# A causal attention stage: the second-pass unit put first in each round, with its masks right behind its scores

## The chip, the core and the metric

The kernel runs on one core of a Trainium2 chip. The metric is the device time of one launch in microseconds, here the median of three runs. A profiled execution, taken by the hardware profiler, gives the trace that is read below.

## The reference

The kernel computes one macaron layer on x of 2 x 512 x 512 (batch, position, channel): half a feed-forward, causal attention, and half a feed-forward again, each on a layer-normalised copy of x and added to x.

```python
x = x + 0.5 * ffn(layernorm(x))        # rms norm, gate and up 512 -> 1792, silu, down
x = x + attention(layernorm(x))
x = x + 0.5 * ffn(layernorm(x))        # the same weights

def attention(x):                      # 32 heads of 16
    q, k, v = split(clip(x @ w_qkv.T, -8, 8))
    q, k = layernorm(q) * q_w + q_b, layernorm(k) * k_w + k_b
    scores = q @ k.T / 4 + slope[head] * (k_pos - q_pos)      # only k_pos <= q_pos
    return softmax(scores) @ v @ w_out.T
```

## The kernel before

Everything stays in SBUF but the normalised q and k, which go through a DRAM tensor (`stacks`) to be laid out by heads. The two feed-forwards and the projections split each operand in a high and a low part and form three products (`product`, lines 1047 to 1052). They are untouched by the change.

**Attention.** The 2 x 32 heads are taken in 16 groups G of four heads (two values of e, which sit at the partitions 0 and 64, and two of j). A *quad* is the q and k of two groups; its eight DMAs (`load_quad`, L429) fill one of three rings, `ring[Q % 3]`. A group is passed twice. In the *first pass* (units A, `first_scores` L1214, `mask_first`) TensorE forms scores with the queries on the partitions, adds the causal mask by small bf16 products (`causal`, L1240), and DVE takes the row maxima (`take_max`, L954 and L957). `shift` makes columns of them on DVE, `turn_shift` (L1269) transposes them on TensorE, `take_shift` (L715) copies them to `m_t` on ACT, and `load_shift` (four small DMAs on SP, L440) puts them into two rows of the ring, where they act as one more row of the contraction. In the *second pass* (units B, `second_scores` L1227, `mask_second`) TensorE forms the scores transposed, less the maximum; ACT takes the exponential (`exp`, L707) into one of four buffers `probs`, and `probs_v` (L1287) multiplies with v, which has a column of ones for the sums. The four head results of a group lie in one bank (PV, 6) at partitions 0, 32, 64 and 96, each from its own column group of the array (`tile_position=(0, 32 * s)`, s = 2j + e). `take_output` (ACT, L723), `turn_output` (L1300, into bank TB, 7) and `normalise_output` (DVE, L982, L985) finish a group.

Each pass of a group has five units (NU); a pair (block, j) in `UNITS_A` or `UNITS_B` is a block of 128 keys or queries of one j. In the second pass units 0 and 1 are 512 columns of one j each; units 2 and 3 are 384 and 128 columns, again of one j each; unit 4 has 256 columns of both.

**The order of the work** is written out by hand: in round s (`STEPS`, 18 of them) and sub-round i, TensorE does unit i of the first pass of group s and of the second pass of group s - 2. So a shift that is made in round s is wanted when round s + 1 begins. Six PSUM banks make three slots of two banks, dealt out in turn by `place_units`; a unit waits (`slot_free`) until the unit three placements earlier has been read: a first-pass unit by DVE (`max_taken`), a second-pass unit by ACT (`exp_done`), a projection by DVE (`x_updated`). TensorE's loop at the top of a sub-round reads:

```python
if s < NG:
    first_scores(s, i)
if s >= 2:
    second_scores(s - 2, i)
if s < NG:
    mask_first(s, i)
if s >= 2:
    mask_second(s - 2, i)
```

Behind that come V products in rounds 0 and 1 (`V_AT`), `turn_shift` in sub-round 1 (3 in round 1), a projection tile in rounds 12 to 15 (`project`, L1324 to L1331, of the first batch's output), late probs-times-V units 3 and 4 of the group before in sub-rounds 0 and 1 (`PV_LATE`), `turn_output` in 3, and probs-times-V units 0, 1 in 3 and 2 in 4 (`PV_AT`). In the rounds 11 to 14 a tile of attention output is transposed at the end (`attn_turn`, L1309). Rounds 16 and 17 have second-pass units only, and the normalisation and transposes for the second FFN.

SP issues all DMAs, in program order, each behind its own waits: in `attention_loads`, `write_staged` (L411, four DMAs a tile of 128 positions, to `stacks`) for the tiles 0 to 7, with quad 0 behind tile 3 and quad 1 behind tile 5, then in each round the shift and, behind the shift in rounds 1, 4, 6, ..., the next quad. ACT and DVE likewise go through their own lists in order.

Of the kernel before, what the change touches and what calls it, by code (L numbers as in the profile page):

```python
# [64 lines left out]
NU = 5  # L65
PV_AT = {3: (0, 1), 4: (2,)}
PV_LATE = {0: 3, 1: 4}
# [58 lines left out]
V_AT = {(0, 0): 3, (0, 2): 4, (0, 4): 5, (1, 0): 6, (1, 2): 7}  # L126


def place_units():

    slot, before, last, taken = {}, {}, {}, 0

    def place(unit, at):
        slot[unit], before[unit] = at, last.get(at)
        last[at] = unit

    for s in STEPS:
        for i in range(NU):
            if s < NG:
                place(("A", s, i), taken % 3)  # L140
                taken += 1
            if s >= 2:
                place(("B", s - 2, i), taken % 3 if s < NG else 1 + taken % 2)
                taken += 1
            if i == 1 and 0 <= s - 1 - FIRST_OUT < QT:
                place(("Y", 0, s - 1 - FIRST_OUT), taken % 3)
                taken += 1
    return slot, before, last
# [37 lines left out]
def build(nc, x_in, w_gu, w_down, w_qkv, w_out, ln_w, qk_norm, con, out):  # L186
    persistent = ExitStack()
    with persistent:
# [182 lines left out]
        def v_bank(t):  # L371

            return (4, 5, 0)[t] if t < 3 else 6 + t % 2
# [25 lines left out]
        def _(sp):  # L399
# [217 lines left out]
        def _(act):  # L617
# [160 lines left out]
        def _(dve):  # L778
# [166 lines left out]
            for t in range(3):  # L945
# [59 lines left out]
            for s in STEPS:  # L1005
                for i in range(NU):
# [4 lines left out]
                    if i == 2 and 0 <= s - 1 - FIRST_OUT < QT:  # L1011
# [35 lines left out]
        def _(pe):  # L1047
# [110 lines left out]
            def v_product(t):  # L1158
# [4 lines left out]
                elif t < 5:  # L1163
                    pe.wait_ge(z_taken, 2 * TILES - 1 + t % 2)
# [15 lines left out]
            for t in range(3):  # L1180
                v_product(t)
                turn_z(2 * TILES - 3 + t)
# [77 lines left out]
            def turn_shift(G):  # L1260

                pe.wait_ge(m_ready, G + 1)
                if G == 0:
                    pe.wait_ge(v_clipped, TILES)
# [7 lines left out]
            def probs_v(G, units):  # L1272
# [8 lines left out]
                for i in units:  # L1281
                    parts = segments(UNITS_B[i], False)
                    width = sum(w for _, _, _, w in parts)
                    for kc, j, col, w in parts:
                        for e in range(2):
                            s = 2 * j + e
                            last = nc.tensor.matmul(ps[32 * s:32 * s + VW, PV, kc * P:S], vext[:, b, kc, head_of(G, e, j), :],  # L1287
                                                    probs[:, (NU * G + i) % PROBS, e * width + col:e * width + col + w],
                                                    start=kc == 0, stop=i == NU - 1, skip_group_check=True,
                                                    tile_position=(0, 32 * s))  # L1290
# [46 lines left out]
            for s in STEPS:  # L1337
                for i in range(NU):
                    if s < NG:
                        first_scores(s, i)  # L1340
                    if s >= 2:
                        second_scores(s - 2, i)
                    if s < NG:
                        mask_first(s, i)
                    if s >= 2:
                        mask_second(s - 2, i)
                    if (s, i) in V_AT:
                        v_product(V_AT[s, i])
                    if (s, i) == (1, 4):
                        pe.wait_ge(v_clipped, TILES - 1)  # L1350
# [17 lines left out]
            for i in PV_LATE:  # L1368
                probs_v(NG - 1, (PV_LATE[i],))
# [68 lines left out]
```

## Time and profile before

| | before |
|---|---|
| median of 3 runs (lowest, highest) | 792.21 us (791.66, 792.69) |
| the profiled execution: its time | 792.61 us |
| its span | 790.7 us |
| TensorE busy | 743.4 us (94%) |
| weight loads busy | 558.1 us (71%) |
| DVE, ACT, POOL busy | 312.9 us (40%), 229.3 us (29%), 264.3 us (33%) |
| mean granted TensorE clock | 0.98 |
| DMA | 55.24 MB in all; the packets of SP's queue take 23.8% of 16 engines' span |

The span is what lies between the first and the last instruction of the profiled execution; its time has the launch around it. Times in the trace are counted from the span's start. Busy TensorE is not TensorE at its peak, as the ends of products are modelled and consecutive ones overlap: the distance from one start to the next is the better measure. The granted clock is 1.00 at 2.4 GHz and 0.50 at 1.2 GHz. A line such as L1227 is that of the kernel's file; an "idle before" in brackets is the time in which the engine had nothing to do ahead of that row, with what ended it.

### The profile page before, as it was taken

The page shows a single profiled execution, that of the slowest core. Times are in us where ns is not written, and L with a number is a line of the kernel's source. Part 1 is how long each engine was busy: PE and PEld are TensorE (multiplying, and loading weights), DVE is VectorE, ACT ScalarE, POOL GpSimd, SP SyncE. Part 2 cuts the span into 40 slices and gives each one's busy share as a digit, 9 for nine tenths or more (in the row PEclk, how much of TensorE's full clock was granted, in tenths as well). Part 3 has the DMA queues.
Part 4 walks back from the last instruction along what each step waited for, and adds up shares of the span by engine and source line. Part 5 has one row for each costly group of instructions (what it writes and reads, how often), then busy time and mean ns, then how long its engine had stood idle before and what let it go on. Part 6 is the DMA issues. An engine that isn't in the chain of part 4 may idle for free.

```text
span 790.7 us, 10792 instructions
## 1 busy us (share of the span) xinstructions
PE 743.4 (94%) x4346; PEld 558.1 (71%) x4346; DVE 312.9 (40%) x507; ACT 229.3 (29%) x364; POOL 264.3 (33%) x240
## 2 busy tenths in 40 slices
PE   3999999999999999859999988889999999999998
PEld 1788888888888888634444445546788888888886
DVE  6422121131155765546666655473631121131111
ACT  4421210112201366124555634375412210022200
POOL 4665630075455466000000200130365540075400
PEclk9999999999999999968999999999999999999999
DMA  7122200021222046660444440010022200021011
GB/s 269 51 81 80 94 27 0 1 80 55 92 77 84 1 140 158 199 189 10 90 91 92 90 113 20 2 42 1 27 80 80 93 27 1 0 80 55 14 53 54
DMA packets 19490, 55.24 MB, mean 70 GB/s; under 512 B 2736, under 2 KB 3248, under 8 KB 17712
## 3 DMA queue, kind: packets, MB, share of 16 engines
q1 hardware_dynamic: 19440, 54.54, 23.8%
q8 instruction: 35, 0.57, 0.3%
q14 instruction: 15, 0.12, 0.0%
HBM read 43.79 MB, written 11.80 MB: 70 GB/s over the span
## 4 chain that ended last, share of the span: by engine, by line
PE 89%; DVE 4%; issue 2%; DMA 2%; ACT 1%; POOL 1%; SPq 1%; ACTq 0%
PE ps L1050 22%; PE ps L1052 22%; PE ps L1051 22%; PE ps L1287 7%; PE ps L1227 4%; PE ps L1214 3%; DVE row_max L957 3%; PE ps L1240 3%; PE ps L1300 1%; PE ps L1324 1%; PE ps L1070 1%; PE ps L1325 1%; DMA x<-x_in 1%; PE ps L1331 1%; PE ps L1139 1%
## 5 line engine op out<-in xcount | busy, mean ns | idle before, releaser
L1050 PE MATMUL ps<-xt_hi,gu_hi 128*128 128x512 f32 x448 | 175.8, 392 | 0.4 <-issue 0.2
L1052 PE MATMUL ps<-xt_lo,gu_hi 128*128 128x512 f32 x448 | 175.3, 391 | 0.0
L1051 PE MATMUL ps<-xt_hi,gu_lo 128*128 128x512 f32 x448 | 174.6, 390 | 0.0
L558 POOL TENSOR_TENSOR act_lo<-act_f,act_hi 128x512 fp32r<-128x512 f32 x56 | 72.9, 1301 | 180.2 <-ACT act_hi L655 180.0
L880 DVE TENSOR_TENSOR act_f<-ps,silu_g 128x512 f32<-128x512 f32 x56 | 38.7, 691 | 222.7 <-PE ps L1052 134.7
L645 ACT ACTIVATE silu_g<-ps 128x512 f32<-128x512 f32 x56 | 33.5, 599 | 300.4 <-PE ps L1052 300.4
L707 ACT ACTIVATE probs<-ps 128x1024 f32<-128x1024 f32 x80 | 82.0, 1025 | 94.9 <-PE ps L1240 94.8
L542 POOL TENSOR_TENSOR gu_lo<-raw,gu_hi 128x1024 fp32r<-128x1024 f32 x28 | 69.4, 2479 | 111.2 <-ACT gu_hi L629 73.1
L957 DVE TENSOR_REDUCE row_max<-ps 128x2 f32<-128x768 f32 (+1 forms) x96 | 80.3, 866 | 57.8 <-PE ps L1240 57.8
L1050 PEld LDWEIGHTS ps<-xt_hi,gu_hi 128*128 128x128 f32 x448 | 84.1, 188 | 18.9 <-issue 1.7
L1051 PEld LDWEIGHTS ps<-xt_hi,gu_lo 128*128 128x128 f32 x448 | 84.1, 188 | 17.9
L1052 PEld LDWEIGHTS ps<-xt_lo,gu_hi 128*128 128x128 f32 x448 | 84.1, 188 | 18.0
L1051 PE MATMUL ps<-wd_hi,act_lo 128*128 128x512 f32 x224 | 88.1, 393 | 0.0
L1050 PE MATMUL ps<-wd_hi,act_hi 128*128 128x512 f32 x224 | 88.0, 393 | 0.0
L1052 PE MATMUL ps<-wd_lo,act_hi 128*128 128x512 f32 x224 | 87.3, 390 | 0.0
L869 DVE SCALAR_TENSOR_TENSOR x<-ps,x 128x512 f32<-128x512 f32 x40 | 27.6, 690 | 117.7 <-PE ps L1052 117.6
L1287 PE MATMUL ps<-probs,vext 128*17 128x384 f32 (+3 forms) x512 | 62.6, 464 | 0.1
L1227 PE MATMUL ps<-ring 54*128 54x512 f32 (+3 forms) x256 | 39.1, 364 | 18.7 <-DVE row_max L957 11.3
L1214 PE MATMUL ps<-ring 52*128 52x512 f32 (+3 forms) x256 | 41.2, 382 | 9.9 <-DVE x L869 7.3
L1214 PEld LDWEIGHTS ps<-ring 52*128 52x128 f32 x256 | 21.5, 195 | 39.3 <-issue 20.7
L1050 PEld LDWEIGHTS ps<-wd_hi,act_hi 128*128 128x128 f32 x224 | 42.0, 188 | 9.6
L1052 PEld LDWEIGHTS ps<-wd_lo,act_hi 128*128 128x128 f32 x224 | 42.1, 188 | 9.1
(104 smaller groups left out, 891.6 us busy)
## 6 DMA issues: line engine op xcount, KB each, us to landing
raw<-w_gu SPq DMA_DIRECT2D x28, 512.0 KB, 3.2
stacks<-staged SPq DMA_DIRECT2D x32, 256.0 KB
raw<-w_down SPq DMA_DIRECT2D x28, 256.0 KB, 2.6
ring<-stacks SPq DMA_DIRECT2D x16, 288.0 KB
ring<-stacks SPq DMA_DIRECT2D x16, 256.0 KB
raw<-w_qkv SPq DMA_DIRECT2D x6, 512.0 KB, 3.2
ring<-stacks SPq DMA_DIRECT2D x16, 176.0 KB
x<-x_in SPq DMA_DIRECT2D x8, 256.0 KB, 7.4
```

Source lines behind the costliest of these rows:

```text
L542: nc.gpsimd.tensor_tensor(lo, v, hi.bitcast(F32), ALU.subtract).then_inc(piece_lo, 1)
L558: nc.gpsimd.tensor_tensor(act_los[f][:, slot_of(c), at], act_fs[f][:, n % 2, :], act_his[f][:, slot_of(c), at].bitcast(F32), ALU.subtract) ...
L645: nc.scalar.activation(silu_gs[f][:, n % 2, :], ps[:, 2 * (n % 2), :], ACT.Silu).then_inc(silu_done, 1)
L707: nc.scalar.activation(probs[:, idx % PROBS, 0:2 * w].rearrange("p (e n) -> p e n", e=2), ps[:, bank:bank + 2, 0:w], ACT.Exp).then_inc(exp ...
L880: nc.vector.tensor_tensor(act_fs[f][:, n % 2, :], ps[:, 2 * (n % 2) + 1, :], silu_gs[f][:, n % 2, :], ALU.mult).then_inc(act_f_ready, 1)
L957: last = nc.vector.tensor_reduce(row_max[:, G % 2, :, j, qt], ps[:, bank:bank + 2, col:col + w], mybir.AxisListType.X, ALU.max)
L1050: nc.tensor.matmul(dst, w[0], v[0], start=first, stop=False)
L1051: nc.tensor.matmul(dst, w[1], v[0], start=False, stop=False)
L1052: return nc.tensor.matmul(dst, w[0], v[1], start=False, stop=last)
L1214: nc.tensor.matmul(ps[:, bank + e, col:col + w].rearrange("p (t n) -> p t n", n=P), ring[p][rows, 0, qt, block_of(G, j), :], ring[p][rows, ...
L1227: nc.tensor.matmul(ps[:, bank + e, col:col + w].rearrange("p (t n) -> p t n", n=P), ring[p][rows, 1, kc, block_of(G, j), :], ring[p][rows, ...
L1287: last = nc.tensor.matmul(ps[32 * s:32 * s + VW, PV, kc * P:S], vext[:, b, kc, head_of(G, e, j), :], probs[:, (NU * G + i) % PROBS, e * wi ...
```

## The change

In each sub-round the second-pass unit comes first, scores and then masks, and the first-pass unit behind it, in TensorE's loop and in `place_units`. `probs_v` sorts the products of its units by block, so that units 2 and 3 of a group, now in one call, alternate. `turn_output` goes to the head of sub-round 3, `take_output` to sub-round 0, the x update of the projection to sub-round 1. At the start, a fourth V product is made ahead of round 0, the first shift is turned in sub-round 1 of round 1, and SP's list changes: quad 1 goes ahead of the writes of tiles 4 and 5, the first shift ahead of those of tiles 6 and 7, quad 2 one round later. The core of the diff:

```diff
-PV_AT = {3: (0, 1), 4: (2,)}
-PV_LATE = {0: 3, 1: 4}
+PV_AT = {2: (0, 1), 4: (2, 3)}
-V_AT = {(0, 0): 3, (0, 2): 4, (0, 4): 5, (1, 0): 6, (1, 2): 7}
+V_FIRST = 4
+V_AT = {(0, 0): 4, (0, 2): 5, (0, 4): 6, (1, 1): 7}
...
+            if s >= 2:
+                place(("B", s - 2, i), taken % 3 if s < NG else 1 + taken % 2)
+                taken += 1
             if s < NG:
                 place(("A", s, i), taken % 3)
-                taken += 1
-            if s >= 2:
-                place(("B", s - 2, i), taken % 3 if s < NG else 1 + taken % 2)
                 taken += 1
...
-            return (4, 5, 0)[t] if t < 3 else 6 + t % 2
+            return (4, 5, 0)[t] if t < 3 else 6 + (t + 1) % 2
...
-                for t in range(TILES):
+                for t in range(QT):
                     write_staged(t)
-                    if t in (3, 5):
-                        load_quad(t // 2 - 1)
+                load_quad(0)
+                load_quad(1)
+                write_staged(QT)
+                write_staged(QT + 1)
                 for s in range(1, NG + 1):
                     load_shift(s - 1)
                     if s == 1:
+                        write_staged(QT + 2)
+                        write_staged(QT + 3)
+                    if s == 2:
                         load_quad(2)
...
-                    if i == (3 if s == 1 else 1) and 0 <= s - 1 < NG:
+                    if i == 1 and 1 <= s <= NG:
                         take_shift(s - 1)
-                    if i == 2 and s >= 3:
+                    if i == 0 and s >= 3:
                         take_output(s - 3)
...
-                    if i == 2 and 0 <= s - 1 - FIRST_OUT < QT:
+                    if i == 1 and 0 <= s - 1 - FIRST_OUT < QT:
                         attn_added(0, s - 1 - FIRST_OUT)
...
-                for i in units:
-                    parts = segments(UNITS_B[i], False)
-                    width = sum(w for _, _, _, w in parts)
-                    for kc, j, col, w in parts:
+                parts = [(i, part) for i in units for part in segments(UNITS_B[i], False)]
+                for i, (kc, j, col, w) in sorted(parts, key=lambda p: p[1][0]):
+                    width = sum(part[3] for part in segments(UNITS_B[i], False))
...
             for s in STEPS:
                 for i in range(NU):
+                    if i == 3 and s >= 3:
+                        turn_output(s - 3)
+                    if s >= 2:
+                        second_scores(s - 2, i)
+                        mask_second(s - 2, i)
                     if s < NG:
                         first_scores(s, i)
-                    if s >= 2:
-                        second_scores(s - 2, i)
-                    if s < NG:
                         mask_first(s, i)
-                    if s >= 2:
-                        mask_second(s - 2, i)
+                    if i == 1 and 1 <= s <= NG:
+                        turn_shift(s - 1)
                     if (s, i) in V_AT:
                         v_product(V_AT[s, i])
...
-                    if i == (3 if s == 1 else 1) and 0 <= s - 1 < NG:
-                        turn_shift(s - 1)
+                    if i == 0 and s >= 3:
+                        probs_v(s - 3, (NU - 1,))
...
-                    if i in PV_LATE and s >= 3:
-                        probs_v(s - 3, (PV_LATE[i],))
-                    if i == 3 and s >= 3:
-                        turn_output(s - 3)
```

What is left out fits waits and lists to this: the V products ahead of round 0 and their clips run to `V_FIRST`, the fourth waits for `z_taken` 15 and the fifth for 16, the first `turn_shift` waits for seven clipped V tiles in place of eight, the warm-up products for eight in place of seven, and behind the last round one `probs_v` call is left in place of two.

## Rows read from the trace of the kernel before

**Rows 1.** The profile page, part 4: the chain that ended last, by engine.

```profile
PE 89%; DVE 4%; issue 2%; DMA 2%; ACT 1%; POOL 1%; SPq 1%; ACTq 0%
```

**Rows 2.** TensorE's timeline at the start: start us, us, line, out<-in, count, [idle before].

```profile
318.71 0.49 PE L1214 MATMUL ps<-ring 52*128 52x512 f32 x2 [2.58 <-issue]
...
327.72 0.50 PE L1214 MATMUL ps<-ring 52*128 52x384 f32 x4
328.21 0.48 PE L1214 MATMUL ps<-ring 52*128 52x256 f32 x4
...
328.80 0.51 PE L1050 MATMUL ps<-v_hi,xt_hi 128*128 128x512 f32 x1
...
349.41 0.80 PE L1227 MATMUL ps<-ring 54*128 54x512 f32 x2 [7.42 <-DMA ring<-m_t]
```

**Rows 3.** The same, of the rounds with a projection and the end of attention.

```profile
457.35 0.66 PE L1309 MATMUL ps<-ident,attn 128*128 128x128 f32 x4
457.94 0.50 PE L1214 MATMUL ps<-ring 52*128 52x512 f32 x2
...
461.33 0.45 PE L1324 MATMUL ps<-wo_hi,at_hi 128*128 128x512 f32 x1
...
464.28 0.62 PE L1287 MATMUL ps<-probs,vext 128*17 128x256 f32 x8
...
467.79 0.50 PE L1214 MATMUL ps<-ring 52*128 52x384 f32 x4 [1.82 <-DVE x L869]
...
522.25 0.50 PE L1227 MATMUL ps<-ring 54*128 54x512 f32 x2
...
541.39 0.50 PE L1050 MATMUL ps<-xt_hi,gu_hi 128*128 128x512 f32 x1
```

**Rows 4.** The same, of round 4, a steady one.

```profile
372.52 0.50 PE L1214 MATMUL ps<-ring 52*128 52x512 f32 x2
...
373.48 1.04 PE L1287 MATMUL ps<-probs,vext 128*17 128x384 f32 x8
...
375.65 0.63 PE L1287 MATMUL ps<-probs,vext 128*17 128x256 f32 x8
...
378.78 0.50 PE L1227 MATMUL ps<-ring 54*128 54x384 f32 x4 [0.99 <-DVE row_max L957]
...
380.15 1.05 PE L1287 MATMUL ps<-probs,vext 128*17 128x512 f32 x8
381.13 0.50 PE L1214 MATMUL ps<-ring 52*128 52x256 f32 x4
...
382.15 1.04 PE L1287 MATMUL ps<-probs,vext 128*17 128x384 f32 x8
383.12 0.51 PE L1214 MATMUL ps<-ring 52*128 52x512 f32 x2
```

**Rows 5.** Busy time by windows: length, then each engine, granted clock, DMA share, GB/s.

```profile
340.00:360.00 20.00, 11.17 (x78) 5.94 (x80) 8.08 (x12) 5.79 (x7) 0.00 (x0) 0.58 0.62 160
380.00:400.00 20.00, 18.03 (x206) 9.48 (x204) 13.90 (x22) 10.87 (x14) 0.00 (x0) 1.00 0.47 90
391.00:392.00 1.00, 1.00 (x12) 0.28 (x6) 0.97 (x4) 0.29 (x1) 0.00 (x0) 1.00 0.20 34
520.00:540.00 20.00, 18.19 (x187) 9.39 (x187) 13.38 (x23) 16.70 (x23) 7.10 (x9) 0.99 0.13 42
```

**Rows 6.** The profile page, part 5: the exponential's group.

```profile
L707 ACT ACTIVATE probs<-ps 128x1024 f32<-128x1024 f32 x80 | 82.0, 1025 | 94.9 <-PE ps L1240 94.8
```

**Rows 7.** Timeline of SP's DMA issues: start us, us, line, out<-in, count.

```profile
305.38 3.18 SPq L429 DMA_DIRECT2D ring<-stacks  x8
...
323.27 14.73 SPq L411 DMA_DIRECT2D stacks<-staged  x8
340.74 2.67 SPq L440 DMA_DIRECT2D ring<-m_t  x4
...
379.44 3.13 SPq L429 DMA_DIRECT2D ring<-stacks  x8
```

More of the change, by code:

```diff
@@ L944, in _ @@
             z_normalise(2 * TILES - 1)
-            for t in range(3):
+            for t in range(V_FIRST):
                 take_v(t)
@@ L1163, in v_product @@
                 elif t < 5:
-                    pe.wait_ge(z_taken, 2 * TILES - 1 + t % 2)
+                    pe.wait_ge(z_taken, 12 + t)
                 else:
@@ L1179, in _ @@
                     turn_z(n - 3)
-            for t in range(3):
+            for t in range(V_FIRST):
                 v_product(t)
-                turn_z(2 * TILES - 3 + t)
+                if t < 3:
+                    turn_z(2 * TILES - 3 + t)
             def free(unit):
@@ L1263, in turn_shift @@
                 if G == 0:
-                    pe.wait_ge(v_clipped, TILES)
+                    pe.wait_ge(v_clipped, TILES - 1)
                 if G >= 3:
@@ L1280, in probs_v @@
                 pe.wait_ge(exp_done, NU * G + units[-1] + 1)
-                for i in units:
-                    parts = segments(UNITS_B[i], False)
-                    width = sum(w for _, _, _, w in parts)
-                    for kc, j, col, w in parts:
[L1285 to L1290, printed above, removed]
+                parts = [(i, part) for i in units for part in segments(UNITS_B[i], False)]
+                for i, (kc, j, col, w) in sorted(parts, key=lambda p: p[1][0]):
+                    width = sum(part[3] for part in segments(UNITS_B[i], False))
+                    for e in range(2):
+                        s = 2 * j + e
+                        last = nc.tensor.matmul(ps[32 * s:32 * s + VW, PV, kc * P:S], vext[:, b, kc, head_of(G, e, j), :],
+                                                probs[:, (NU * G + i) % PROBS, e * width + col:e * width + col + w],
+                                                start=kc == 0, stop=i == NU - 1, skip_group_check=True,
+                                                tile_position=(0, 32 * s))
                 last.then_inc(pv_step, len(units))
@@ L1349, in _ @@
                     if (s, i) == (1, 4):
-                        pe.wait_ge(v_clipped, TILES - 1)
+                        pe.wait_ge(v_clipped, TILES)
                         keep_warm(WARM, PV).then_inc(warmed, 1)
-                    if i == (3 if s == 1 else 1) and 0 <= s - 1 < NG:
-                        turn_shift(s - 1)
+                    if i == 0 and s >= 3:
+                        probs_v(s - 3, (NU - 1,))
                     if i == 1 and 0 <= s - 1 - FIRST_OUT < QT:
                         project(0, s - 1 - FIRST_OUT)
-                    if i in PV_LATE and s >= 3:
-                        probs_v(s - 3, (PV_LATE[i],))
-                    if i == 3 and s >= 3:
-                        turn_output(s - 3)
                     if i in PV_AT and s >= 2:
@@ L1367, in _ @@
                         turn(2, TURNS_AT[s, i])
-            for i in PV_LATE:
-                probs_v(NG - 1, (PV_LATE[i],))
+            probs_v(NG - 1, (NU - 1,))
             def last_attention(j):
```

## The prediction

> **What bounds the kernel now.** I read the chain that ended last first [rows 1]: nearly nine tenths of the span is TensorE. The change touches only the attention stage, so everything outside it (two thirds of the span) stays as it is and the question is how long TensorE takes from the first scores at 318.71 [rows 2] to the first gate product of the second FFN at 541.39 [rows 3], 222.7 us. I then read TensorE's timeline of that stretch round by round. Four kinds of stretch show.
>
> The *steady rounds*: round 4 runs from 372.52 to 383.12 [rows 4], 10.60 us, and the round starts 372.52 and 457.94 [rows 3, 4] hold eight of them plus one 0.6 us transpose of an attention tile, 85.4 us. TensorE is the bound but for one hole: the scores of second-pass unit 3 wait 0.99 us for a row maximum. DVE and ACT work 13.9 and 10.9 us of 20, at a granted clock of 1.00 [rows 5]. The *rounds with a projection* (12 to 15) last from 457.94 to 522.25, 64.3 us, with another wait, 1.82 us for the x update [rows 3]. The *start*: TensorE idles 2.58 us for ring 0 and 7.42 us for the first shift [rows 2], and round 4 begins only at 372.52. The *tail* (rounds 16 and 17) takes 19.1 us, and there ACT is busy 16.70 of 20 us [rows 5].
>
> The profiled execution took 792.61 us for its span of 790.7; my sum is made against it. The median of the runs is 792.21, so 0.4 comes off at the end.
>
> **The change, part by part.** *Order of the units.* With B_i ahead of A_i the bank pair three placements back is A_(i-2) for B_i and B_(i-1) for A_i. B_i now waits for a row maximum begun a whole sub-round earlier; A_i waits for the exponential of B_(i-1), which starts once B_(i-1)'s masks are in, that is before A_(i-1)'s scores. Worked through a round, both are done by the time they are wanted to within some 0.1 us: an exponential takes 1.03 us [rows 6], and between the two points lie A_(i-1), the other work of the sub-round and B_i. So the hole of 0.99 us goes; what is late next is TensorE itself. The masks right behind their scores cost a little: two first-pass units in a row with masks take 0.49 us up to the next unit and 0.59 up to another kind of product (327.72, 328.21, 328.80) [rows 2], 1.08 a pair, against 1.02 for the pair at 381.13 [rows 4]. Five pairs: 0.3 us a round more. Nearest from below is nothing.
>
> *Units 2 and 3 in one probs-times-V call, sorted by block.* Unit pair (0, 1) has 8 instructions of 512 columns in 0.98 us up to the next score; unit 3 alone, and unit 2 alone, have 8 of 384 and 128 columns and take as long (373.48 and 382.15, each 0.97 to the next work) [rows 4]. The half as many columns take the same time because unit 2 fills only two of the four column groups and unit 3 the other two. Interleaved, they should take what (0, 1) takes: 0.98 for both, so 0.97 a round is gained. Bounds: nothing, if they don't overlap, and 0.97. I take 0.97, since unit 4, which alternates over all four groups in just this order, needs 0.56 for 8 of 256 [rows 4].
>
> TensorE's round is then 10.60 - 0.99 - 0.97 + 0.3 = 8.9 us. The DVE work of a round, about 7.4 us, and ACT's 6 fit under it.
>
> *The shift's way through the DMA queue.* What is late next in every second round is the transfer. The shift of round s must land by the first instruction of round s+1, and a quad issued in an even round must land two rounds later. Now the quad's issue starts 6.9 us after its round's start (379.44) [rows 4, 7]; 11.6 us later, at 391, the stream is down to 34 GB/s [rows 5], and the shift issued behind it is among the last. I take 12.4 from the quad's issue to the shift's landing, between 11.6 and 13. After the change the issue stands at about 6.5 us (one probs-times-V call of 0.98 leaves the front of the round, unit 4's of 0.56 enters it), and the shift behind it lands at 6.5 + 12.4 = 18.9. Two TensorE rounds are 17.8, so a pair takes 18.9, against 21.2 now. Four pairs and the one transpose: 76.2, a gain of **9.2**. By the Trainium skill's page "DMA: Bandwidth & Descriptors", section "Queues, rings and completion order", each DMA engine takes a ring's descriptors in order, so a small transfer stays behind a large one; the 7.42 us wait agrees, as the shift's issue began at 340.74 and its data was there at 349.41 [rows 2, 7].
>
> *The start.* The fourth V product now fills the 2.58 us hole and saves its clock loss, and the first shift is turned two units earlier. Ahead of it in the queue now lie quads 0 and 1 and the writes of two tiles, no longer four. From 305.38 to 349.41 the queue passed two quads and two pairs of writes, 44.0 us [rows 2, 7]; a quad alone takes 12.0 (11.6 to 12.4), so a pair of writes takes (44.0 - 24.0) / 2 = 10.0. Shift 0 lands at 305.4 + 34.0 = 339.4; TensorE, free of holes, wants it near 337, so it waits some 2.5 us. The writes of tiles 6 and 7 come next, so shift 1 lands at 349.9, as round 2 (some 8.5 us) ends; quad 2 and shift 2 follow at 362.5, which is when round 4 begins, against 372.52: a gain of **10.0**. The moved DMAs are all in this sum: 16 writes, 24 quad transfers, 12 shifts, every one on SP's queue. POOL's queue is not moved past.
>
> *Rounds 12 to 15.* Per round 8.9, the 2.9 us of 12 projection products (461.33 to 464.28) and 0.6 of a transpose (457.35) [rows 3]: 12.4, 49.6 in all against 64.3, **14.7** gained. The 1.82 us wait goes since the x update is taken before the third maximum and the slot is wanted only by the fourth B unit. The rest comes from the two waits behind the transpose, the low clock after them, and the merge. No pair limit applies here, a pair being 24.8.
>
> *The tail.* TensorE loses two merged calls and a wait, but ACT has nearly as much to do as before; I take **1.0** of the possible 3.
>
> Sum: 9.2 + 10.0 + 14.7 + 1.0 = 34.9; 792.6 - 34.9 = 757.7 for a profiled execution, 757.5 for the median.
>
> **The rivals.** *A. The transfer does not bind.* If quads drain faster without the writes between them and the shift is not held, pairs are 17.8 and the start ends some 3 us earlier: 757.5 - 4.4 - 3.1 = 750. For it: the quad's bulk has passed at 391, 0.8 earlier than I count. Against: the 7.42 us wait.
>
> *B. Part of the gain is given back.* Where units 2 and 3 don't overlap (the change then doesn't do what it says), rounds of 9.9 make pairs of 19.8: 0.9 x 4 + 0.97 x 4 + 0.5 = 8 us, 765.5. Where instead each wait at a round's head drops the clock for the first sub-round and a half (an estimate: 3 us of work at half speed, 1.5 us lost), four pairs and two waits in the start lose 9, 766. Against the first: unit 4's time; for the second: the granted clock was 0.58 in the slice after the long wait [rows 5].
>
> *C. Slower.* The first instruction of a round is now one that waits for a DMA, with nothing of the round ahead of it (before, A_0 went ahead). If that wait leaves TensorE at 1.2 GHz for whole rounds, as it did between 340 and 360, a round takes 17.8 in place of 8.9, less the wait: some 8.1 more. From 34.9 / 8.1 = 4.3 such rounds on the change loses; at six it ends at 806. The Trainium skill's page "TensorE: Matmul & The Clock Gate", section "HAM oscillation", tells of a kernel whose clock fell in every turn of a loop that waits for a DMA. Against it: waits of about 1 us in each round now go with a granted clock of 1.00 [rows 4, 5].
>
> **How the numbers follow.** Forecast (751 to 764) 0.50; A (746 to 751) 0.18; B (764 to 773) 0.22; a start that is delayed more than I think, or new waits in the projection rounds (773 to 790) 0.05; C 0.04; no change that can be told 0.01. A measurement here tells 0.2%, 1.6 us, from none. The range 746 to 773 leaves out about 0.1 with the middle cases and takes in both bounds of the merge and of the landing. Faster 0.95, same 0.01, slower 0.04.
>
> **What would show it.** Right: the wait for the row maximum ahead of the fourth B unit is gone; one call of 16 probs-times-V instructions in about 1 us; round starts 18 to 19 us apart by twos, with a short wait for the shift at even rounds; round 4 beginning near 362; projection rounds of about 12.4. Wrong: rounds above 10 us, a granted clock well under 1.00 between 370 and 480, or TensorE waiting for exponentials.

## The result and the profile after

The changed kernel takes **765.52 us** (median of four runs, 761.88 to 765.89) against 791.97 for the kernel before on the same chip: ratio 0.9655, 95% interval 0.9624 to 0.9685. The forecast was 757.5 within 746 to 773: the sign and the range held, and the likeliest value was 8 us too low. The profiled execution took 765.89 us, its span is 764.0, its mean granted clock 0.982. It is set here against the 757.7 that the sum gave for a profiled execution.

The heads of the rounds, each the first score of the first second-pass unit, from TensorE's timeline (start, length, line, out<-in, count; in brackets the idle time ahead and its releaser):

```profile
340.42 0.50 PE L1233 MATMUL ps<-ring 54*128 54x512 f32 x2
...
352.38 0.51 PE L1233 MATMUL ps<-ring 54*128 54x512 f32 x2 [2.23 <-DMA ring<-m_t]
...
365.33 0.51 PE L1233 MATMUL ps<-ring 54*128 54x512 f32 x2
...
374.13 0.50 PE L1233 MATMUL ps<-ring 54*128 54x512 f32 x2
...
385.03 0.50 PE L1233 MATMUL ps<-ring 54*128 54x512 f32 x2 [2.04 <-DMA ring<-m_t]
...
396.69 0.50 PE L1233 MATMUL ps<-ring 54*128 54x512 f32 x2
...
405.48 0.50 PE L1233 MATMUL ps<-ring 54*128 54x512 f32 x2
...
412.66 0.50 PE L1220 MATMUL ps<-ring 52*128 52x256 f32 x4 [0.23 <-ACT probs L712]
...
413.27 1.06 PE L1292 MATMUL ps<-probs,vext 128*17 128x384 f32 x16
414.26 0.51 PE L1233 MATMUL ps<-ring 54*128 54x512 f32 x2
...
425.18 0.49 PE L1233 MATMUL ps<-ring 54*128 54x512 f32 x2 [2.07 <-DMA ring<-m_t]
...
433.97 0.50 PE L1233 MATMUL ps<-ring 54*128 54x512 f32 x2
...
446.21 0.51 PE L1233 MATMUL ps<-ring 54*128 54x512 f32 x2
...
458.49 0.50 PE L1233 MATMUL ps<-ring 54*128 54x512 f32 x2
...
495.28 0.51 PE L1233 MATMUL ps<-ring 54*128 54x512 f32 x2
...
514.71 0.50 PE L1055 MATMUL ps<-xt_hi,gu_hi 128*128 128x512 f32 x1
```

These are the rounds 2 to 13, round 16 and the second FFN. An undisturbed round (4, 7, 8, 10) is the distance between two heads, 8.8 us, against 10.60 [rows 4]. The 0.99 us hole is gone, and the probs-times-V call of 16 takes 0.99 from 413.27 to 414.26. Round 12 takes 12.28. But three heads wait 2.0 to 2.2 us for the shift, and the rounds 3, 6 and 11 take 12.95, 11.66 and 12.24 from their heads on, in which the waits at the heads aren't counted. For the rounds 3 and 6 the windows (length, then each engine, granted clock, DMA share, GB/s) tell why:

```profile
353.00:362.00 9.00, 9.00 (x61) 4.30 (x59) 3.74 (x4) 3.94 (x5) 0.00 (x0) 0.50 0.85 163
...
387.00:393.00 6.00, 6.00 (x43) 2.92 (x37) 2.80 (x4) 2.55 (x4) 0.00 (x0) 0.50 0.16 40
...
405.00:414.00 9.00, 8.77 (x118) 4.84 (x113) 7.23 (x13) 5.61 (x7) 0.00 (x0) 1.00 0.17 44
```

Behind the waits of 2.23 and 2.04 TensorE ran at 1.2 GHz for at least nine and six microseconds; round 8 ran at 2.4 throughout. Round 11 is read further below. Stretch by stretch, against the forecast: round 4 begins at 365.33 (362.5 forecast, **+2.8**); the rounds 4 to 11 take 80.88 (76.2, **+4.7**); the rounds 12 to 15 take 49.07 (49.6, **-0.5**); the tail from 495.28 to 514.71 takes 19.43 (18.1, **+1.3**). The sum, +8.3 on 757.7, is to 0.1 the 765.9 that was measured.

### The profile page after: what moved, and what is told of

Same layout as the page of the kernel before. It is cut to its first block, busy times and chain, and to the rows that moved or that the text cites. A ratio compares the mean times of both kernels' runs of the same rounds, so it can differ in the third digit from the quotient of the medians.

```text
span 764.0 us, 10792 instructions
## 1 busy us (share of the span) xinstructions
PE 730.5 (96%) x4346; PEld 554.0 (73%) x4346; DVE 314.1 (41%) x507; ACT 227.7 (30%) x364; POOL 264.9 (35%) x240
## 4 chain that ended last, share of the span: by engine, by line
PE 89%; DMA 3%; SPq 2%; ACT 2%; DVE 2%; issue 1%; POOL 1%; ACTq 0%; DVEq 0%
PE ps L1055 23%; PE ps L1057 23%; PE ps L1056 23%; PE ps L1292 4%; PE ps L1233 3%; PE ps L1220 2%; PE ps L1246 2%; DMA ring<-m_t 2%; ACT probs L712 2%; PE ps L1305 1%; PE ps L1075 1%; SPq L411 1%; SPq L440 1%; PE ps L1329 1%; PE ps L1330 1%
## 5 line engine op out<-in xcount | busy, mean ns | idle before, releaser
L1233 PE MATMUL ps<-ring 54*128 54x512 f32 (+3 forms) x256 | 41.8, 386 | 8.4 <-DMA ring<-m_t 6.3
L1292 PE MATMUL ps<-probs,vext 128*17 128x256 f32 (+3 forms) x512 | 47.1, 465 | 1.5 <-ACT probs L712 1.5
L1056 PEld LDWEIGHTS ps<-wd_hi,act_lo 128*128 128x128 f32 x224 | 42.1, 188 | 8.8
```

What stands on the lines that cost most here:

```text
L1056: nc.tensor.matmul(dst, w[1], v[0], start=False, stop=False)
L1233: nc.tensor.matmul(ps[:, bank + e, col:col + w].rearrange("p (t n) -> p t n", n=P), ring[p][rows, 1, kc, block_of(G, j), :], ring[p][rows, ...
```

## The experiments

Times are medians with the ratio to the kernel before on the same chip and its 95% interval. "The changed kernel" is the one above. The first table has the rows of TensorE's timeline that each verdict rests on: where round 4 begins, and how long the rounds 4 to 11, 12 to 15 and the tail take. Between executions the stretch ahead shifts by up to about 1 us (quad 0 was issued between 305.1 and 306.0), and by more where a wait there is followed by low clock: the two kernels with the later quads in halves, GpSimd uncut and cut, have the same program up to round 9, yet stand 3.2 us apart at round 4.

| kernel | round 4 at | rounds 4-11 | 12-15 | tail |
|---|---|---|---|---|
| before | 372.52 | 85.4 | 64.3 | 19.1 |
| changed | 365.33 | 80.9 | 49.1 | 19.4 |
| no overlap of units 2, 3 | 362.23 | 80.2 | 51.3 | 18.3 |
| all quads in halves | 365.99 | 77.1 | 49.1 | 18.0 |
| later quads in halves | 363.08 | 79.3 | 49.1 | 18.0 |
| the same, GpSimd cut in four | 359.91 | 74.0 | 49.1 | 17.4 |
| the same, last writes dealt out | 357.25 | 74.6 | 49.1 | 17.4 |

**Where does the shorter round come from?** Four kernels. The merge alone, on the order of the kernel before:

```diff
-PV_AT = {3: (0, 1), 4: (2,)}
-PV_LATE = {0: 3, 1: 4}
+PV_AT = {3: (0, 1), 4: (2, 3)}
+PV_LATE = {1: 4}
```

> The kernel before with one thing of the change: units 2 and 3 of a group in one call in sub-round 4, sorted by block. Theory (the two halves of the array work side by side): the call of 16 takes about 1.0 us in place of 1.94 in two calls, every steady round falls from 10.60 to about 9.63, and the kernel from 792 to 778 to 781. Rival (sorting does nothing, the gain is all in the order of the units): 16 instructions take 1.94 us, the round stays at 10.6 and the kernel at 791 to 793.

Measured: 799.9 us, ratio 1.0099 (1.0084 to 1.0114), 1% slower. The rounds stay at 10.6. The waits of TensorE from 315 to 540 (total, times, longest), first of this kernel and then of the kernel before:

```profile
PE ps L1227 <- DVE row_max L957: 23.3, 24, 1.4
```

```profile
PE ps L1227 <- DVE row_max L957: 11.3, 15, 1.0
```

What the merge saved came back as a second wait for a row maximum in each round, 0.95 at unit 1, since nothing now stands between the round's first units. In some rounds the clock fell behind it (round 5: 13.0).

The changed kernel with the first-pass unit ahead again (in the dealing of the slots too), and the masks behind both scores:

```diff
                 for i in range(NU):
...
-                    if s >= 2:
-                        second_scores(s - 2, i)
-                        mask_second(s - 2, i)
                     if s < NG:
                         first_scores(s, i)
+                    if s >= 2:
+                        second_scores(s - 2, i)
+                    if s < NG:
                         mask_first(s, i)
+                    if s >= 2:
+                        mask_second(s - 2, i)
```

> The changed kernel with the first-pass unit ahead again (places, scores, and the masks of both behind both scores), all else as changed. Theory (in the changed kernel a pair of rounds ends with the landing of the shift behind the quad, about 19.7 us, so the order of the units is half hidden): the hole ahead of the fourth second-pass unit is back, rounds without a wait go from 8.8 to 9.4 to 9.6, pairs stay at 19.5 to 20, projection rounds grow by some 0.6 to 4 us each; the kernel takes 768 to 776. Rival (the order of the units is the gain): about 1 us a round over 14 rounds, above 778.

Measured: 777.15 us, 0.9813 (0.9795 to 0.9832). Rounds of 10.64, with everything else of the change in place. Two waits in its round 4, and their sum over the stage:

```profile
371.12 0.50 PE L1233 MATMUL ps<-ring 54*128 54x384 f32 x4 [0.55 <-DVE row_max L962]
...
375.82 0.51 PE L1233 MATMUL ps<-ring 54*128 54x256 f32 x4 [0.98 <-DVE row_max L962]
```

```profile
PE ps L1233 <- DVE row_max L962: 25.9, 39, 1.5
```

With the first pass ahead the way from its scores through DVE's maximum to the second-pass unit that takes its slot sets 10.6 a round, wherever the probs-times-V calls stand. The two gains don't add: the order has to open this way before a saved call is worth anything. The 15 us that this kernel still gains lie outside the steady rounds (the rounds 4 to 11 take 88.8). Its round 4 begins at 366.94, 5.6 earlier than before, and its rounds 12 to 15 take 54.2 in place of 64.3, at a granted clock of 1.00 and without a wait for x. In the kernel before these rounds ran at 0.92 in the mean, with these waits for x (457.9 to 522.3):

```profile
PE ps L1214 <- DVE x L869: 7.3, 4, 1.8
```

So it is the other handling of the projection, and not the order of the units, that took these waits away; the order and the merge bring the last 5 us there (49.1).

The order of the products within the merged call:

```diff
-                for i, (kc, j, col, w) in sorted(parts, key=lambda p: p[1][0]):
+                for i, (kc, j, col, w) in parts:
```

> The changed kernel, units 2 and 3 in one call but not sorted by block. Theory (sorting makes the halves overlap): the call takes 1.9 us in place of 0.99, rounds without a wait 9.7 in place of 8.8; in the pairs this eats the 2 us wait for the shift, so only the projection rounds and the tail show it in full, 4 to 6 us; 766 to 771. Rival (consecutive products of different column groups overlap whatever their order): the call keeps its 1 us and the kernel its 762 to 766.

Measured: 764.44 us, 0.9659 (0.9622 to 0.9697), the same; the call still takes 1.0 us to the next score. Sorting is worth nothing; units 2 and 3 overlap because they follow each other at once.

The same units in two calls, with scores between:

```diff
-PV_AT = {2: (0, 1), 4: (2, 3)}
+PV_AT = {2: (0, 1), 3: (2,), 4: (3,)}
```

> The changed kernel with units 2 and 3 in two probs-times-V calls, behind the fourth and the fifth sub-round, with the scores of both passes between them, so that they cannot overlap. If the merge is worth 0.97 a round as forecast, the rounds that no transfer holds go from 8.8 to 9.7 to 9.8. The four pairs of rounds that wait for a shift (19.7 to 20.5 now) absorb it: their waits of 2.0 to 2.2 go, and with them the clock falls; the four projection rounds go from 12.27 to 13.2. Time 766 to 772. Rival: the saving of the merge comes from the order of the sub-rounds and not from overlap, rounds stay at 8.8 and the time at 765.5.

Measured: 763.92 us, 0.964 (0.9609 to 0.9671): not to be told from the changed kernel. An undisturbed round takes 9.4, so the overlap is worth 0.6 a round, not the 0.97 forecast. Why not, from TensorE's timeline of round 5:

```profile
379.03 0.51 PE L1233 MATMUL ps<-ring 54*128 54x256 f32 x4
...
379.48 0.49 PE L1220 MATMUL ps<-ring 52*128 52x256 f32 x4
...
380.07 1.04 PE L1292 MATMUL ps<-probs,vext 128*17 128x384 f32 x8
...
382.06 0.50 PE L1233 MATMUL ps<-ring 54*128 54x512 f32 x2 [0.94 <-DMA ring<-m_t]
```

Here the last first-pass unit follows 0.45 behind its second-pass unit; in the changed kernel it follows 0.89 behind (411.77 to 412.66), as without a call in between it waits for the exponential. That eats 0.44 of the 0.97. What remains, 0.6 a round, is hidden as well: the head's wait for the shift falls from 2.0 to 0.94, and the rounds 4 to 11 take 80.2. Round 4 also begins 3.1 earlier, and the tail is 1.1 shorter. The granted clock is 0.998 in the mean: it was 0.50 from 343.3 to 346.6, in round 2, and 1.00 from 347 to 500, with six waits for the shift of at most 1.40.

**What holds the shift?** The quads 3 to 7 issued from GpSimd's queue:

```diff
-                    if s >= 4 and s % 2 == 0 and s // 2 + 1 < QUADS:
-                        load_quad(s // 2 + 1)
...
             for s in STEPS:
+                if s >= 4 and s % 2 == 0 and s // 2 + 1 < QUADS:
+                    load_quad_pool(s // 2 + 1)
```

> The changed kernel with the quads 3 to 7 issued from GpSimd's queue at the head of the round, the shifts alone on SP's queue. Theory (the 2 us waits at the heads of the rounds 6 and 10 are for a shift that stands behind a quad in SP's queue, and the low clock behind them is their cost): the waits go, rounds 4 to 11 take 8.8 each but for the one after the output weights are split, 5 to 9 us are gained, 756 to 761. Rival (the shift's own four transfers are what takes so long, or the transfers share the engines whatever their queue): the waits stay at about 2 us and the time at 762 to 767.

Measured: 783.89 us, 0.9895 (0.988 to 0.991). The shifts came later, not sooner. GpSimd's issue of a quad, and the head that the next shift holds up:

```profile
382.99 3.98 POOL L595 DMA_DIRECT2D ring<-stacks  x8 [20.13 <-PE ps L1263]
```

```profile
396.75 0.79 PE L1250 MATMUL ps<-ring 54*128 54x512 f32 x2 [3.35 <-DMA ring<-m_t]
```

From the quad's issue to the shift's landing it is 13.8 us, as in the changed kernel (below), although the two lie in different queues. So order within one queue is not needed for the delay. The DMA records of the traces show what the two have in common. Here the shift, issued at 387.85, moves its 32 packets of 512 B between 394.94 and 395.66, while the quad's packets run from 384.19 to 395.92. In the changed kernel the shift issued at 377.45 moves its 32 packets between 383.32 and 383.95, and the quad's last ends at 384.28. In both the small transfer moves as the large one ends; why another queue doesn't let it pass stays open. That the kernel is slower is not the price of the queue alone, as the edit moves the quad too: it now goes ahead of its own round's shift, so that round takes 12.2 (384.52 to 396.75), where the changed kernel has a pair of rounds in which to wait.

TensorE kept busy ahead of the wait, to price the fall of the clock alone:

```diff
+                    if G % 2 == 0 and 4 <= G <= 8:
+                        slot_free(("B", G, i))
+                        keep_warm(8, bank)
                     pe.wait_ge(shift_loaded[G % 2], 64 * (G // 2 + 1))
```

> The changed kernel with 8 idle-data products of TensorE into the bank of the first second-pass unit ahead of the wait for the shift in each second round (groups 4, 6, 8). Theory: of the 1.6 us by which each pair of rounds is above the sum of its transfer and its work, a half or more is the fall of the clock behind the wait; with TensorE kept busy the clock stays at 1.00, the pairs become 18.9 to 19.3, and the time falls by 2 to 4 us to about 762. Rival: the landing of the shift alone sets the pair, the clock has no part; pairs stay at 19.7 and the time at 765.5 or above it.

Measured: 763.64 us, 0.9638 (0.9601 to 0.9674): the same. The clock stayed at 1.00 in the rounds 4 to 11, and these took 79.6 in place of 80.9; the first three pairs stayed at 19.4 to 19.8. The eight products took 1.90 and only the head of round 6 still waited behind them (0.27). But the last packets of the shift, at 402.7 and 422.4 in the DMA records, lie 1.1 to 1.2 ahead of the heads of the rounds 8 and 10, as they lie 1.1 ahead of the heads that wait in the changed kernel (383.9 and 424.1), so these heads could hardly have come sooner. The rival holds: the landing sets a pair, and the fall, where it came, added about 1 us to one pair (20.45 against 19.39).

Each quad in two halves by group, one half behind each shift:

```diff
-            def load_quad(Q):
+            def load_quad(Q, h):
...
-                    if s == 2:
-                        load_quad(2)
-                    if s >= 4 and s % 2 == 0 and s // 2 + 1 < QUADS:
-                        load_quad(s // 2 + 1)
+                    if s >= 2 and s // 2 + 1 < QUADS:
+                        load_quad(s // 2 + 1, s % 2)
```

> The changed kernel with each quad loaded in two halves, one group each, one half in each round behind that round's shift. Theory: what holds each second shift is a whole quad in flight on the same DMA engines (12 to 13.6 us); a half takes some 6 to 7 and has passed before the next shift is issued. The waits of 2.0 to 2.2 at the heads of the rounds 6 and 10 go and with them the half clock behind them, all rounds from 4 to 11 are 8.8 to 9.0, 80.9 us become 71 to 73, and the time falls to 752 to 760. Rival: halves of 512 B pieces in place of 1024 B or more take as long as a whole, so every round waits for its shift, rounds are 10 or more and the time is 768 or above.

Measured: 762.44 us, 0.9623 (0.9596 to 0.965), short of what was expected. The rounds 3 to 5 take 8.8 to 8.9 and no later wait for a shift is above 0.8, so the long waits behind whole quads are gone. But the rounds 4 to 11 take 77.1, not 71 to 73: the rounds 6 to 8 take 9.2 to 9.6, and 10 and 11 together 22.2, of which more below. (The pieces are 1024 B in place of 8192 B in the DMA records, not the sizes that the expectations give.) The other loss is at the start:

```profile
344.29 0.80 PE L1233 MATMUL ps<-ring 54*128 54x512 f32 x2 [7.48 <-DMA ring<-m_t]
...
357.19 0.50 PE L1233 MATMUL ps<-ring 54*128 54x512 f32 x2 [1.70 <-DMA ring<-m_t]
```

**The start.** The same with the last tile's writes behind the second shift and half a quad:

```diff
                         write_staged(QT + 2)
-                        write_staged(QT + 3)
                     if s >= 2 and s // 2 + 1 < QUADS:
                         load_quad(s // 2 + 1, s % 2)
+                    if s == 2:
+                        write_staged(QT + 3)
```

> The kernel with half quads, and the writes of the last tile moved behind the second shift and the first half of quad 2. Theory: the wait of 2.23 at the head of round 3 and the half clock behind it (12.95 for a round that else takes 8.8) come from the second shift lying behind the writes of two tiles; with one tile's writes behind it the wait shrinks to under 1, round 3 takes 9 to 10, and the time is 2 to 4 us below that of the kernel with half quads alone. Rival: the write of the last tile then lands late and holds quad 3 (which needs it), or the shift is held by the quads and not by the writes; the time is the same or above.

Measured: 764.3 us, 0.9636 (0.9595 to 0.9677): no gain. The wait of 1.70 at round 3 is gone, and one of 1.53 stands at round 4. The writes hold whichever shift comes behind them.

Then quads 0 and 1 whole again, the later ones in halves, and these writes as in the last:

```diff
-                for Q in range(2):
-                    for h in range(2):
-                        load_quad(Q, h)
+                load_quad(0)
+                load_quad(1)
```

> The changed kernel with quads 0 and 1 loaded whole, all later quads in halves by group, one half behind each shift, and the writes of the last tile behind the second shift and the first half of quad 2. Theory: in the kernel with half quads the halves of quads 0 and 1, in pieces half as long, kept the first shift back (wait 7.48, round 2 begins at 344.3), which gave away what the later rounds gained; with these whole, round 2 begins at 340 to 341 without a long wait, rounds 4 to 10 stay at 8.8 to 9.2, and the time is 4 to 6 us below that of the kernel with all quads in halves: 755 to 759. Rival: the first shift is late because of the writes and not because of the halves; round 2 begins at 344 again and the time stays at 762.

Measured: 759.02 us, 0.9568 (0.9551 to 0.9584). Round 2 begins at 340.60 without a wait, and the rounds 5 to 9 take 8.78 each. So it was the halves of the first two quads that kept back the first shift. Two losses are left: 2.66 at the head of round 4 with low clock behind it, and the rounds 10 and 11, 22.3 together.

**A copy that GpSimd holds up.** DVE's copies of the maxima in the rounds 9 and 11 of the changed kernel, then GpSimd's subtraction, then TensorE's waits:

```profile
415.14 0.17 DVE L975 CAST mcols<-row_max 128x16 fp32r<-128x16 f32 x1
...
434.86 1.79 DVE L975 CAST mcols<-row_max 128x16 fp32r<-128x16 f32 x1
```

```profile
434.25 2.37 POOL L547 TENSOR_TENSOR wo_lo<-raw,wo_hi 128x1024 fp32r<-128x1024 f32 x1 [8.57 <-ACT wo_hi L634]
```

```profile
436.92 0.33 PE L1275 MATMUL ps<-ident_r,mcols 128*128 128x128 f32 x1 [0.47 <-DVE mcols L976]
438.05 0.79 PE L1233 MATMUL ps<-ring 54*128 54x384 f32 x4 [0.81 <-DVE row_max L962]
```

The copy ends (436.65) when the subtraction ends (436.62). The copy for round 10 was held as well (1.78 at 423.92), without a loss, as TensorE then waited 2.07 for the shift. In the kernel before the same subtraction started 0.88 behind the start of the copy and met nothing (its timelines of the two engines):

```profile
436.44 0.17 DVE L970 CAST mcols<-row_max 128x16 fp32r<-128x16 f32 x1
```

```profile
437.32 2.38 POOL L542 TENSOR_TENSOR wo_lo<-raw,wo_hi 128x1024 fp32r<-128x1024 f32 x1 [117.64 <-ACT wo_hi L629]
```

The four subtractions of the stage cut in four each:

```diff
-                nc.gpsimd.tensor_tensor(lo, v, hi.bitcast(F32), ALU.subtract).then_inc(piece_lo, 1)
+                for at in at_piece[p[0], p[1]] if p in WO_PIECES or p in [("gu", 1, c) for c in GU_AT.values()] else ((),):
+                    at = (slice(None),) + at
+                    last = nc.gpsimd.tensor_tensor(lo[at], v[at], hi[at].bitcast(F32), ALU.subtract)
+                last.then_inc(piece_lo, 1)
```

> The kernel with quads 0 and 1 whole and halves behind, with GpSimd's four subtractions of 128x1024 in the attention stage (wo_lo, gu_lo) cut in four of 128x256 each. Theory: DVE's copy of the row maxima takes 1.79 us in place of 0.17 in round 11 because GpSimd's 2.37 us subtraction runs beside it and it ends when that ends; cut in four, the copy is held for at most some 0.6 us, the waits of TensorE for mcols and row_max (0.5 to 1.2 each) in round 11 and at the start of round 16 vanish with the half clock behind them, and the time is 2 to 4 us below that of the kernel without the cut. Rival: the copy is slow for another reason or the next piece takes over at once; nothing changes.

Measured: 754.78 us, 0.9521 (0.9499 to 0.9543), 4.2 below the one before. DVE and GpSimd in round 11:

```profile
425.31 0.17 DVE L985 CAST mcols<-row_max 128x16 fp32r<-128x16 f32 x1
425.52 0.63 DVE L986 TENSOR_TENSOR mcols<-row_max,mcols 128x16 fp32r<-128x16 f32 x1
```

```profile
424.70 2.79 POOL L556 TENSOR_TENSOR wo_lo<-raw,wo_hi 128x256 fp32r<-128x256 f32 x4 [6.14 <-ACT wo_hi L644]
```

A piece takes about 0.7, so the first one ends near 425.4 and the second near 426.1. The copy (0.17) ends at 425.48 and the next DVE instruction, held to 0.63 (0.18 else), at 426.15: each still ends with a piece, but a piece is short. The rounds 10 and 11 take 18.4 in place of 22.3, the tail 17.4 in place of 18.0, together the 4.2 within 0.3; the earlier round 4 of this execution is not the cut's.

The kernel with later quads in halves again (uncut), without the overlap of units 2 and 3, by the edit above:

> The kernel with quads 0 and 1 whole and halves behind, with units 2 and 3 in two probs-times-V calls that cannot overlap. Theory: the merge is worth 0.6 a round where no transfer holds the round (9.39 against 8.80), and it was hidden in the changed kernel only because its rounds of whole quads are held by the shift; with halves nothing hides it: rounds 4 to 11 go from 8.9 to 9.4, the projection rounds from 12.27 to 12.87, and the time is 5 to 7 us above that of the same kernel with the merge. Rival: the granted clock falls less often without the merge (0.998 in the mean, against 0.98) and pays for it; the time is the same within 2 us.

Measured: 761.07 us, 0.9602 (0.9585 to 0.9619), 2.1 above the same with the merge. Rounds of 9.4 and 12.87 show the 0.6 a round: 5.5 us over the rounds 5 to 9 and 12 to 15. What pays for most of it stands in three rounds. Round 4 takes 9.40 in place of 13.08, with a wait for the shift of 0.72 in place of 2.66 and a clock of 1.00 from 364 to 439. The rounds 10 and 11 take 19.4 in place of 22.3, because here the copies miss GpSimd's subtractions; DVE and GpSimd in round 11:

```profile
429.79 0.17 DVE L979 CAST mcols<-row_max 128x16 fp32r<-128x16 f32 x1
```

```profile
430.08 2.37 POOL L551 TENSOR_TENSOR wo_lo<-raw,wo_hi 128x1024 fp32r<-128x1024 f32 x1 [7.04 <-ACT wo_hi L638]
```

So the rival's clock (0.993 in the mean against 0.987) is one part of what pays and the copy that is no longer held another, and this run doesn't part them.

Last, on the kernel with the cut subtractions, the last tile's four writes dealt out over the rounds 2 to 5:

```diff
-                    if s == 2:
-                        write_staged(QT + 3)
+                    if 2 <= s <= 5:
+                        write_staged(QT + 3, (s - 2,))
```

> The kernel with half quads from quad 2 on and GpSimd's subtractions cut in four, with the four writes of the last tile dealt out, one behind the half quad of each of the rounds 2 to 5. Theory: the wait for the shift at the head of round 4 (3.37, and a round 4 of 11.64 behind it in place of 8.8) comes from the third shift being issued behind that tile's four writes (3.4 us of issue at 351.1, shift at 354.5); with one write there the wait is under 1, round 4 starts 2.5 to 3.5 us earlier and takes 8.8 to 9.5, and the time is 3 to 6 us below the 754.8 of that kernel: 749 to 752. Rival: the shift is held by what is in flight of the whole start (quad 1, the writes of tile 6, the half quad), and the writes that are dealt out hold the shifts of the rounds 5 and 6 in turn; the time stays at 754 to 756.

Measured: **750.81 us**, 0.9483 (0.9468 to 0.9498), the fastest. The heads of the rounds 2 to 6:

```profile
340.24 0.51 PE L1247 MATMUL ps<-ring 54*128 54x512 f32 x2 [1.42 <-DMA ring<-m_t]
...
348.47 0.50 PE L1247 MATMUL ps<-ring 54*128 54x512 f32 x2
...
357.25 0.51 PE L1247 MATMUL ps<-ring 54*128 54x512 f32 x2
...
366.32 0.51 PE L1247 MATMUL ps<-ring 54*128 54x512 f32 x2 [0.20 <-DMA ring<-m_t]
...
376.25 0.50 PE L1247 MATMUL ps<-ring 54*128 54x512 f32 x2 [1.07 <-DMA ring<-m_t]
```

Round 4 begins 8.1 us earlier than in the changed kernel and 2.7 earlier than in the one that this builds on, whose wait of 3.37 at that head is gone. The intervals of the two ratios only just part (0.9498 and 0.9499). The dealt-out writes cost some of it again, waits of 0.2 to 1.1 at the rounds 5 to 8, as the rival said; the mean clock is 0.999.

## Why the prediction was right and where it was not

*The round*: 8.9 forecast, 8.8 measured, by a sum whose terms were wrong. I subtracted the hole and the merge as if independent. On the old order the merge is worth nothing, without the new order the round stays at 10.64, and on the new order it is worth 0.6. That leaves 10.60 - 9.4 = 1.2 for the order, against 0.99 less 0.3 for the masks: one term too small and one too large, so that 8.9 came so close is partly luck. I also put the overlap down to the sorting, which has no part in it.

*The pair of rounds*: that the shift behind a quad sets it was right, and two waits of 2.0 to 2.1, at the heads of the rounds 6 and 10, show it. The term that was mis-sized is the 12.4 us from the quad's issue to the shift's landing. SP's issue of the quad in round 4 of the changed kernel, 6.06 behind the head at 365.33:

```profile
371.39 3.13 SPq L429 DMA_DIRECT2D ring<-stacks  x8
```

From there to the head at 385.03 it is 13.64, and the pair takes 6.06 + 13.64 = 19.70, 0.8 above the forecast. Over four pairs that is 3.2. (The heads of the rounds 8 and 12 don't wait, as low clock and the held copy had made the rounds before them longer than the landing; the pairs of 19.4 to 19.8 at full clock, in the kernel kept busy, bear it out.) The rest of the +4.7 is 0.75 for the clock in round 6 (a pair of 20.45), and 0.7 for the copy that GpSimd held up in round 11 (21.03, less 0.6 for the transpose and 19.70). That collision I had not looked for, though the two rows lay 0.88 us apart in the trace of before, and the change moved them against each other. The reason I gave, a place in the queue, was too narrow, as with the quad in another queue the delay was the same 13.8. The Trainium skill's page "DMA: Bandwidth & Descriptors", section "Queues, rings and completion order", says that each engine works off a ring in order; the one queue of the changed kernel agrees with it, where the shift's packets ran from 383.32 to 383.95, at the end of the quad's.

*The start*: a gain of 10.0 forecast, 7.2 measured. Quad 0 was to land as before and the fourth V product to fill the hole. But with quad 1 right behind it the first scores stood at 321.00, against 318.71 [rows 2]:

```profile
321.00 0.50 PE L1220 MATMUL ps<-ring 52*128 52x512 f32 x2 [1.68 <-DVE vext L941]
```

0.63 of this is a later issue of quad 0 (306.01 for 305.38). The DVE work that the row names ended at 320.04, so it was not what came last. With the quads in halves by group the first scores began at 319.00 without a wait. And shift 1 was to land at 349.9 (339.4 and 10.0, the terms of that sum, make 349.4); it was issued at 347.57, behind eight writes (SP's issues), and TensorE had it at 352.38:

```profile
335.87 2.67 SPq L440 DMA_DIRECT2D ring<-m_t  x4
338.59 8.94 SPq L411 DMA_DIRECT2D stacks<-staged  x8
347.57 2.82 SPq L440 DMA_DIRECT2D ring<-m_t  x4
```

I had counted these writes as transfers, but not the 8.94 us that SP takes to issue them: the shift's data was ready at 344.46 (ACT's copy). That a quicker issue alone would have helped is not shown, as the writes still moved at 203 GB/s from 347.5 to 351.5, and the shift's packets ran from 351.18 to 351.68, right at their end. Round 3 waits 2.23 and then runs at half clock: 12.95, where it takes 8.78 in the last kernel above. So round 4 begins late without a wait at its head. It was held by this round and not, as forecast, by quad 2 and shift 2; these, by the 13.64 from a quad's issue (350.57), would have come near 364.2, an estimate, itself 1.7 above the forecast.

*The rounds with a projection* (49.07 for 49.6) came as forecast, and without the waits for x; they rest on the same 8.9 a round. *The tail* gave no gain, 19.43: one more copy held up by GpSimd (1.79 at 496.17, then a wait of TensorE of 1.24 at 498.22) and low clock behind it. With the subtractions cut it takes 17.4, so the 1.0 I took was there to be had.

*The rivals*: A, the transfer doesn't bind, is out. Of B, the overlap was there and the loss of clock behind waits came in part, in the rounds 3 and 6 and not behind the wait of 2.07 at round 10; its 766 is near the result by luck, as most of the 8.3 us is the landing, the start and GpSimd. C didn't come: low clock lasted for most of round 3 and a part of round 6, not round after round. The Trainium skill's page "TensorE: Matmul & The Clock Gate", section "HAM oscillation", has a clock that falls in each turn of a waiting loop; here it fell behind two of three waits of 2.0 to 2.2 us, and in the two kernels with six to seven waits for the shift of at most 1.4 us the mean stayed at 0.998 and 0.999.

*The signs*: the gone wait for the row maximum, the call of about 1 us and the projection rounds came as named. Pairs of 18 to 19 us and round 4 near 362 did not, and signs of being wrong did: the rounds 3, 6 and 11 are above 10 us, the granted clock is 0.95 from 370 to 480, and TensorE waits for exponentials, though little (3.3 us in 13 waits from 365 to 495).

Left open: whether it is quad 1 behind it that makes quad 0 land later (moving quad 1 alone wasn't tried), why another queue doesn't help the shift, and why one wait of 2.07 left the clock alone.

## What to carry to other kernels

Terms that lie on the same chain don't add: ask of each saving what is late next once the others are in, as a merge that costs 1% alone is worth 0.6 us a round behind the right order. A small urgent transfer is helped by keeping what is in flight beside it small (half the quad a round, one write a round); putting the large one in another queue left its delay as it was. After a reorder, lay the trace's rows of GpSimd and DVE beside each other: work that missed its neighbour by a microsecond may now meet it.

## What the hardware showed unexpectedly

A DVE copy of 128x16 takes 0.17 us alone and 1.78 to 1.81 beside a GpSimd subtraction of 128x1024 that began before it, ending with it; beside the same work in four pieces it took 0.17, and the next instruction 0.63, each ending as a piece ended. DVE's row maximum at 433.54, read from PSUM, kept its 1.22 us though the subtraction began within it. Issuing is work too: 16 transfers of whole quads took SP 6.9 us at the start, the same data in 32 halves, in pieces of 1024 B in place of 8192 B, 24.6. And a transfer of 32 packets of 512 B that was issued behind a quad moved only as the quad ended, from SP's queue as well as with the quad in GpSimd's.
